# Attention with a dense adjacency: twelve tiles turned by DMA transposes instead of nine, with a ScalarE copy, a moved pass and a moved first step of the end

**Profiler page.** How to read it: one execution, slowest core, us unless ns; L and a number is a source line. 1 busy time by engine, 2 the same in 40 slices (tenths; PEclk the granted TensorE clock), 3 DMA queues, 4 the chain that set the end, 5 groups by cost and what they waited for, 6 DMA issues and landing times.

```text
span 346.0 us, 4911 instructions
## 1 busy us (share of the span) xinstructions
PE 323.3 (93%) x1700; PEld 176.6 (51%) x1700; DVE 256.1 (74%) x385; ACT 243.2 (70%) x413; POOL 280.1 (81%) x207
## 2 busy tenths in 40 slices
PE   5689989989998999998899998999999999999985
PEld 5445545545454554554455454545545455464545
DVE  4998977678657876578588388868777768686795
ACT  5757777657865886679568658866949469586674
POOL 2921279568999899999998999999899979879772
PEclk9999999999999999999999999999999999999999
DMA  7999859616398639919793896679878997823024
GB/s 208 417 396 422 327 221 355 231 52 243 74 332 353 244 63 313 425 52 304 230 387 112 199 378 243 251 160 361 311 148 331 256 333 238 289 48 75 1 103 142
DMA packets 51000, 83.29 MB, mean 241 GB/s; under 512 B 39072, under 2 KB 39840, under 8 KB 42784
## 3 DMA queue, kind: packets, MB, share of 16 engines
q1 hardware_dynamic: 50832, 82.91, 70.2%
q10 hardware_dynamic: 144, 0.07, 0.1%
HBM read 71.43 MB, written 2.10 MB: 213 GB/s over the span
## 4 chain that ended last, share of the span: by engine, by line
PE 44%; POOL 25%; ACT 15%; DVE 10%; issue 6%; POOLq 0%; DVEq 0%; ACTq 0%
PE S L903 14%; POOL DL L411 11%; POOL XSL L396 11%; ACT S L502 5%; PE accD L960 5%; PE TZ L927 5%; DVE M L742 3%; PE accX L979 3%; PE accX L978 3%; ACT XH L511 3%; ACT S L504 3%; PE accD L954 3%; PE accD L952 3%; ACT XSH L519 3%; POOL DH L407 3%
## 5 line engine op out<-in xcount | busy, mean ns | idle before, releaser
L411 POOL TENSOR_TENSOR DL<-M,DH 128x1024 f16<-128x1024 f32 x64 | 136.5, 2132 | 4.4
L502 ACT ACTIVATE S<-S,scale 128x1024 f32<-128x1024 f32 x72 | 78.6, 1092 | 71.9 <-PE S L903 71.9
L733 DVE SCALAR_TENSOR_TENSOR M<-S,M 128x1024 f32<-128x1024 f32 x56 | 68.2, 1218 | 52.6 <-ACT S L504 52.5
L742 DVE SCALAR_TENSOR_TENSOR M<-S,M 128x1024 f32<-128x1024 f32 x72 | 87.3, 1214 | 12.1 <-ACT S L504 11.9
L407 POOL CAST DH<-M 128x1024 f16<-128x1024 f32 x64 | 66.4, 1038 | 30.7 <-DVE M L742 30.3
L504 ACT ACTIVATE S<-S 128x1024 f32<-128x1024 f32 x72 | 72.6, 1008 | 2.4
L903 PE MATMUL S<-xhi 128*128 128x512 f16 x144 | 54.6, 379 | 4.0 <-DVE M L742 2.5
L903 PE MATMUL S<-xlo,xhi 128*128 128x512 f16 x144 | 54.6, 379 | 0.0
L903 PE MATMUL S<-xhi,xlo 128*128 128x512 f16 x144 | 54.6, 379 | 0.0
L511 ACT ACTIVATE XH<-TZ 128x512 f16<-128x512 f32 x76 | 41.6, 596 | 16.1 <-PE TZ L927 16.1
L748 DVE TENSOR_TENSOR XL<-TZ,XH 128x512 f16<-128x512 f32 x76 | 48.6, 680 | 3.4 <-ACT XH L511 3.2
(11 more groups left out here) (127 smaller groups left out, 344.2 us busy)
## 6 DMA issues: line engine op xcount, KB each, us to landing
M<-in_adj SPq DMA_DIRECT2D x64, 1024.0 KB, 7.1
xrow<-in_x SPq DMA_DIRECT2D x8, 256.0 KB, 5.2
xT<-in_xt SPq DMA_DIRECT2D x8, 256.0 KB, 6.9
out<-xrow SPq DMA_DIRECT2D x7, 256.0 KB, 2.2
out<-xrow SPq DMA_DIRECT2D x3, 64.0 KB, 1.5
XH<-XSH SPq DMA_TRANSPOSE x9, 4.3
XL<-XSL SPq DMA_TRANSPOSE x9, 4.3
wrow<-in_wt SPq DMA_DIRECT2D x1, 64.0 KB, 3.1
```

Of the source, the lines that this page charges most:

```text
L411: nc.gpsimd.tensor_tensor(DL[t.d % 2][:, part, :], M[slot(t.tileD)][:, part, :], DH[t.d % 2][:, part, :], ALU.subtract).then_inc(s_LD, 1)
L502: nc.scalar.activation(half, half, ACT.Tanh, scale=scale[:, :]).then_inc(s_tanh, 1)
L733: nc.vector.scalar_tensor_tensor(tile, S[:, part, :], PSCALE, tile, ALU.mult, ALU.mult) \
L742: nc.vector.scalar_tensor_tensor(tile, S[:, part, :], PSCALE, tile, ALU.mult, ALU.mult) \
```

**Starting point.**

| | before |
|---|---|
| time, median of 3 runs (lowest to highest) | 348.13 us (347.73 to 348.17) |
| profiled execution: own time, span | 347.9 us, 346.0 us |
| granted TensorE clock | 1.00 in every stretch of 20 us |
| TensorE (PE) busy | 323.3 us (93%), x1700 |
| VectorE (DVE) busy | 256.1 us (74%) |
| ScalarE (ACT) busy | 243.2 us (70%) |
| GpSimd (POOL) busy | 280.1 us (81%) |
| PE busy in 0 to 20, in 320 to 346 us | 12.68 of 20, 20.62 of 26 us |
| ScalarE's copy of half a tile to fp16 (line 519) | x18, mean 1.055 us |
| ScalarE idle before a tanh (line 502), for TensorE | 71.9 us, 34 times |

**Computes.**

```python
# x: 4096 x 128, A_shape: 4096 x 4096 of zeros and ones, W: 128 x 128
y = norm(x, axis=-1, keepdims=True)
A = x @ x.T / (y @ y.T) * b
A = exp(tanh(A / 8.0) * 8.0) * A_shape
A = A / sum(A, axis=-1, keepdims=True)
x = x + (A @ x) @ W.T + bias
x = (x - mean(x)) / sqrt(var(x) + 1e-5)       # over the 128 features
```

**Patch.** Units 8, 12, 16, 19, 23, 26, 28, 30, 32 were turned by DMA; now units 4, 8, 11, 13, 17, 19, 22, 24, 26, 28, 30, 32 are. In those twelve the second half of the straight high copy `DH` is made by ScalarE in the next step, between that step's two pairs of tanh and exp, and no longer by GpSimd. Where unit g-2 has no turned tile (g-1 is 3, 6, 10, 15, 21), TensorE does the low straight pass of g-1 right after its high pass, ahead of the second eight transposes. The first instruction of the Newton chain (variance times 1/D plus epsilon) is done by ScalarE a step earlier, and VectorE waits for it.

```diff
-        QUEUED = (8, 12, 16, 19, 23, 26, 28, 30, 32)
+        QUEUED = (4, 8, 11, 13, 17, 19, 22, 24, 26, 28, 30, 32)
...
 # GpSimd, parts_D
-                    pool.wait_ge(s_mD, 2 * t.g + h + 1)
-                    nc.gpsimd.tensor_copy(DH[t.d % 2][:, part, :], M[slot(t.tileD)][:, part, :]).then_inc(s_HD, 1)
+                    if h == 0 or not t.highA:
+                        pool.wait_ge(s_mD, 2 * t.g + h + 1)
+                        nc.gpsimd.tensor_copy(DH[t.d % 2][:, part, :], M[slot(t.tileD)][:, part, :]).then_inc(s_HDP, 1)
...
-                    pool.wait_ge(s_HD, 2 * t.d + h + 1)
+                    if h == 1 and t.highA:
+                        pool.wait_ge(s_HDA, t.dA + 1)
+                    else:
+                        pool.wait_ge(s_HDP, t.dP + h + 1)
...
 # ScalarE
+            def high_D(t):
+                part = slice(2, C)
+                if t.d >= 2:
+                    act.wait_ge(s_aggD, t.g - 1)
+                act.wait_ge(s_mD, 2 * t.g + 2)
+                nc.scalar.activation(DH[t.d % 2][:, part, :], M[slot(t.tileD)][:, part, :], ACT.Copy).then_inc(s_HDA, 1)
...
-                    if g not in FINISH:
+                    if g not in FINISH or h == 0:
                         exponentials(t, h)
-                    elif h == 0:
-                        exponentials(t, 0)
+                    if h == 0 and p1 is not None and p1.queued:
+                        high_D(p1)
+                    if g in FINISH and h == 0:
                         exponentials(t, 1)
...
+                if g == UNITS - 2:
+                    done = slice(0, C * LATE)
+                    act.wait_ge(s_ssy, LATE)
+                    nc.scalar.activation(std[:, done], var[:, done], ACT.Identity, scale=1.0 / D, bias=epsc[:, :]) \
+                        .then_inc(s_spread, 1)
...
 # VectorE, rstd_of_first_blocks
-                dve.wait_ge(s_ssy, LATE)
-                nc.vector.tensor_scalar(std[:, done], var[:, done], 1.0 / D, EPS, ALU.mult, ALU.add).then_inc(s_early, 1)
-                dve.wait_ge(s_early, 1)
+                dve.wait_ge(s_spread, 1)
...
 # TensorE, high_D
-                    if c % 2 == 0:
-                        pe.wait_ge(s_HD, 2 * t.d + c // 2 + 1)
+                    if c == 2 and t.highA:
+                        pe.wait_ge(s_HDA, t.dA + 1)
+                    elif c % 2 == 0:
+                        pe.wait_ge(s_HDP, t.dP + c // 2 + 1)
...
 # TensorE, the steps
+                alone = p1 is not None and p1.split and p2 is not None and not p2.pair
+                if alone:
+                    low_D(p1)
                 if p2 is not None and p2.pair and not soon:
                     high_X(p2)
...
-                if p1 is not None and p1.split:
+                if p1 is not None and p1.split and not alone:
                     low_D(p1)
```

More of the change, by code:

```diff
@@ L138, in adj_attention_layernorm @@
         s_mX = sem("s_mX")
-        s_HD = sem("s_HD")
+        s_HDP = sem("s_HDP")
+        s_HDA = sem("s_HDA")
         s_LD = sem("s_LD")
@@ L167, in adj_attention_layernorm @@
         s_early = sem("s_early")
+        s_spread = sem("s_spread")
         s_oP = sem("s_oP")
@@ L185, in adj_attention_layernorm @@
             t.d = sum(o.split for o in units)
+            t.highA = g in QUEUED
+            t.dA = sum(o.highA for o in units)
+            t.dP = 2 * t.d - t.dA
             t.q = sum(o.pair for o in units)
@@ L437, in _ @@
                 if n < LATE:
-                    pool.wait_ge(s_early, 12)
+                    pool.wait_ge(s_early, 11)
                 else:
@@ L782, in rstd_of_first_blocks @@
                 i32 = mybir.dt.int32
-                dve.wait_ge(s_ssy, LATE)
-                nc.vector.tensor_scalar(std[:, done], var[:, done], 1.0 / D, EPS, ALU.mult, ALU.add).then_inc(s_early, 1)
-                dve.wait_ge(s_early, 1)
+                dve.wait_ge(s_spread, 1)
                 nc.vector.tensor_scalar(bits[:, done], std[:, done].bitcast(i32), 1, None, ALU.logical_shift_right) \
                     .then_inc(s_early, 1)
-                dve.wait_ge(s_early, 2)
+                dve.wait_ge(s_early, 1)
                 nc.vector.tensor_scalar(near[:, done].bitcast(i32), bits[:, done], -1.0, 1597463007.0, ALU.mult, ALU.add) \
@@ L791, in rstd_of_first_blocks @@
                 for n in range(3):
-                    dve.wait_ge(s_early, 3 * n + 3)
+                    dve.wait_ge(s_early, 3 * n + 2)
                     nc.vector.scalar_tensor_tensor(step[:, done], near[:, done], -0.5, std[:, done], ALU.mult, ALU.mult) \
                         .then_inc(s_early, 1)
+                    dve.wait_ge(s_early, 3 * n + 3)
+                    nc.vector.tensor_tensor(step[:, done], step[:, done], near[:, done], ALU.mult).then_inc(s_early, 1)
                     dve.wait_ge(s_early, 3 * n + 4)
-                    nc.vector.tensor_tensor(step[:, done], step[:, done], near[:, done], ALU.mult).then_inc(s_early, 1)
-                    dve.wait_ge(s_early, 3 * n + 5)
                     nc.vector.scalar_tensor_tensor((near, near, rstd)[n][:, done], step[:, done], 1.5, near[:, done],
```

**Estimate beforehand.** The prediction took TensorE to bound the kernel, so its own work and few idle stretches count. Its terms summed as 348.1 - 5.2 - 3.5 - 1.5 - 0.5 + 1.5 = 338.9 us; it forecast 339.0 us, range 335.5 to 344.5 us.

**Outcome.** New time over old: 0.9784, so faster.

| | before | after |
|---|---|---|
| time, median of 4 runs (lowest to highest) | 348.14 us (347.73 to 348.17) | 340.42 us (340.23 to 340.64) |
| profiled execution: own time, span | 347.9, 346.0 us | 340.23, 338.5 us |
| TensorE busy | 323.3 us | 319.3 us |
| VectorE, ScalarE, GpSimd busy | 256.1, 243.2, 280.1 us | 248.9, 254.0, 279.7 us |

The ratio of the times is 0.9784, with a 95% interval from 0.9772 to 0.9797: the change takes 7.7 us off. The time lies in the predicted range, 1.4 us above the predicted 339.0 us.

What follows compares the result with a forecast made beforehand.

Steps and rivals of the forecast that it cites:

- What bounds the kernel: Whole kernel: TensorE bounds it, busy 323.3 of 346.0 us; ScalarE alone waits 71.9 us for its cosines.
- The transposes: TensorE, three more units turned by DMA: 48 transposes fewer, eight in 0.87 us, 5.2 us saved, all on the path.
- The low straight pass in the wait for the transpose banks: TensorE, five steps without turned passes: a 0.86 us pass fills waits of 6.6 us; 3.5 of possible 4.3 us saved.
- The shorter chain of GpSimd: GpSimd, queued units: chain 1 us shorter in each, so most of the 3.1 us of DL waits goes; 1.5 us saved.
- The first Newton instruction: VectorE, Newton chain: its first instruction, 1.35 us on the path, leaves VectorE; 0.5 us saved.
- The suspicion: VectorE, Newton chain: the long first instruction stands behind a GpSimd instruction, a wait the next one would inherit.
- ScalarE's copy between the pairs: ScalarE, twelve short steps: a 1.06 us copy delays the masks' second half, and the next cosines may wait; 1.5 us added.
- The rival way to the slower side: Cosines-ScalarE-VectorE chain without slack in twelve steps: each longer by the whole copy, 12.7 us, giving 350 us; chance of slower 0.07.

**Why the prediction came near, and which of its steps were wrong.**

The main cause of the 7.7 us is that ScalarE took one copy of 1.04 us from GpSimd in each unit turned by DMA. With that alone, in the kernel before and its nine tiles, the time was 343.7 us, 4.5 us less; with all of the change except that, it was 348.73 us, 0.27% slower than before. The other parts bring some 3 us, and only on top of it. When the copy was kept on GpSimd but cut short, so that ScalarE had none, the time was 341.12 us: what pays is GpSimd's time. The predicted time, 339.0 us, was met within 1.4 us by luck: two terms were 3.4 and 3.0 us too high, and a third was 3.0 us too low with nine tiles and 6.8 us too low with twelve.

**What bounds the kernel.** The prediction said TensorE, by its 93% busy and ScalarE's idle time behind its cosines, and added up TensorE's savings. This is the step that failed. TensorE and GpSimd take turns: GpSimd was busy 81% of the whole span, but 182.95 of the 200 us from 60 to 260 us (191.0 us after the change), and in a unit turned by DMA it had four subtractions of 2.13 us and two copies of 1.04 us, 10.6 us of work, where TensorE's step without transposes can be done in 7.77 us. What TensorE saves beyond the pace of GpSimd, or of the masks that come from ScalarE and VectorE, is waited for a step later.

**The transposes, 5.2 us.** The work did go: 256 instead of 304 transposes. But with nine tiles and the rest of the change the time was 342.18 us, so three more tiles gave 1.8 us, and with twelve tiles but the copies on GpSimd nothing was left of any gain. Each brings GpSimd 4.3 us of subtractions for the 1.75 us that it takes off TensorE, and GpSimd falls behind: one step with transposes took 11.17 us instead of the usual 9.52 us, with GpSimd at work for 14.8 us without a gap until then. Late steps cost 3.6 us more with twelve tiles than with nine, by the waits in them mostly for GpSimd.

**The low straight pass in the wait for the transpose banks, 3.5 us.** The waits were the ones named, and they fell from 6.6 to 1.8 us. With the pass put back they were 6.6 us again and the time only 0.5 us longer, 340.93 us: each of the five steps gained 0.86 us and the step behind it gave back 0.5 to 0.9 us. In all five steps behind, the cosines waited 0.31 us by the trace for the masks from VectorE, and in three of them TensorE waited 0.40 us more for GpSimd's DL.

**The shorter chain of GpSimd, 1.5 us.** Right in mechanism, far too small. It is worth 4.5 us with nine tiles and 8.3 us with twelve (348.73 against 340.42 us), both net of ScalarE's price. The prediction took its size from the row of waits for DL, 3.1 us in nine places. In the kernel with the copy alone, the nine steps behind such units were shorter by 4.85 us together. A row of waits on TensorE shows less than the delay: a matmul is drawn 0.379 us long, though the next starts 0.215 us after it (four take 0.86 us), so each wait has 0.16 us hidden under the tail of the matmul before it. In one such step the row says 0.50 us, and the step lost 0.67 us (9.33 against 8.66 us). In the nine steps there were nine such waits and one more, of 0.2 us for the copy `DH`: 3.1 + 0.2 + 10 x 0.16 = 4.9 us. The Trainium skill, Trainium Kernel Development and Optimization, section "Performance Expectations", warns of the same for another use: matmul busy time misleads, since matmuls are pipelined.

**The first Newton instruction, 0.5 us.** Right in mechanism. With it back on VectorE the time was 340.72 us, not to be told from 340.42 us, and the last stretch of the trace was 0.2 us longer. The suspicion held: the next instruction, 0.18 us long otherwise, took 1.24 us in its place and ended 0.04 us after GpSimd's running subtraction.

**ScalarE's copy between the pairs, +1.5 us.** The sign was right and the size near: 0.9 us, in two steps among the last, each right behind one with the copy, where the cosines then wait 0.27 us by the trace for the late masks (10.41 to 10.86 us each). With nine tiles no other step shows such a price; with twelve, two have waits for masks of under 0.1 us. The rival way to the slower side, a step longer by the whole copy in all twelve, did not occur: ScalarE had idled 71.9 us before its tanhs, and now idles 54.1 us.

How the gain splits among the low pass and the end on nine tiles was not run one by one; together, beside the copy, they give 1.3 us there (343.7 to 342.18 us, by the ratios 0.9872 and 0.9835).

**What to carry to other kernels.**

Take the engine's load from the stretch and from the unit with most work, not from the whole span: 81% on average hid units in which GpSimd had 10.6 us to do, where TensorE's steps take 9.52 or 7.77 us. Before adding work to such an engine for the sake of a busier one, take work off it. The copy of 1.04 us taken off GpSimd gave 0.5 us a unit with nine tiles and 0.7 us with twelve; 1.75 us taken off TensorE gave 0.6 us a unit with the copies moved, and without that the whole rest of the change gave nothing. A filled gap counts only if the next wait behind it has slack, so follow the engine through the next step before booking it.

**What the runs showed of the hardware.**

- A tensor_scalar of VectorE on 20 columns took 1.24 and 1.42 us beside a running GpSimd subtraction and 0.18 us without one, and ended 0.02 to 0.05 us after it; the tensor_tensor right before it, with one operand in PSUM, had run beside the same subtraction in 0.68 us, its usual time. Moving the first such instruction off only handed the wait to the second.
- A fp32 to fp16 copy of 128x1024 took 1.04 us on GpSimd and 1.05 us on ScalarE: the move had no price in length, only in place.
- A GpSimd copy of 128x8 took 0.19 us.
- Twelve instead of nine pairs of DMA transposes left their time from issue to landing where it was, 4.3 and 4.4 us (before 4.3 us both), with the queue's share going from 70.2% to 77.6%; the loads of the adjacency took 7.7 instead of 7.1 us, and no engine waited for them.
